# Row mixing with the mixed rows as standing operand: the projection leaves its result by row, and GpSimd adds the bias to the returning x

### What does this kernel compute?

```python
def _L1_conv_ref(x, Wqk, bqk, Wv, bv, Wproj, bproj):    # x: B=1, F=64, T=128, D=128; H = 4 heads
    scale = 1.0 / jnp.sqrt(jnp.asarray(D, x.dtype))
    xm = jnp.mean(x, axis=2)
    qk = (xm @ Wqk + bqk).reshape(B, F, H, D, 2)
    q = qk[..., 0] * scale
    k = qk[..., 1] * scale
    scores = jnp.einsum('bfhd,bghd->bhfg', q, k) / TEMP
    w = jax.nn.softmax(scores, axis=-1)
    v = (x @ Wv + bv).reshape(B, F, T, H, D)
    out = jnp.einsum('bhfg,bgthd->bfthd', w, v)
    out = out.reshape(B, F, T, H * D)
    return out @ Wproj + bproj
...
x = x + _L1_conv_ref(_ln_c(x), L1_conv_Wqk, ...)
t = _to_tokens(x)
t = t + _L1_ffn_ref(_ln_t(t), ...)                       # 8 experts, follows the mixing
```

### What does the change do?

The projection swaps its operands: 128 columns of ZT (128 tokens of one head) stand, U passes, and the result lies with tokens on partitions, as x does. ScalarE's second copy, YT and the transposes go; VectorE adds the projection straight from PSUM, and its copy of group g+2 comes ahead of the addition of group g. The bias can no longer be ScalarE's per-partition bias: it becomes a row repeated on all partitions, made in `mix_weights` by a product with bv broadcast as standing operand and one VectorE addition, and GpSimd adds it to each quarter of x as that returns.

```diff
-    BV, BP = local("bv", [P, LH]), local("bp", [P, 1])
+    BV, BP = local("bv", [P, LH]), local("bp", [P, C])
...
-            nc.scalar.activation(CB[:, :], p_c[:, 0:1], ACT.Identity, bias=BP[:, :])
...
-            link(nc.vector.tensor_copy(W2[:, :], p_mean[:, 0:LH * F]))
+            nc.vector.tensor_copy(W2[:, :], p_mean[:, 0:LH * F])
+            link(nc.vector.tensor_tensor(CB[:, :], p_c[:, 0:C], BP[:, :], ALU.add))
...
-                nc.tensor.matmul(p_c[:, 0:1], WP[:, h, :], BV[:, h:h + 1], start=(h == 0), stop=(h == LH - 1))
+                nc.tensor.matmul(p_c[:, 0:C], BV[:, h:h + 1].to_broadcast([C, P]), WP[:, h, :], start=(h == 0), stop=(h == LH - 1))
...
+        @block.gpsimd
+        def _(pool):
+            for k in range(BACK):
+                tiles = slice(k * TILES // BACK, (k + 1) * TILES // BACK)
+                pool.wait_ge(x_back[k], 32)
+                nc.gpsimd.tensor_tensor(X[:, tiles, :], X[:, tiles, :], CB[:, :].unsqueeze(1).to_broadcast([P, TILES // BACK, C]),
+                                        ALU.add).then_inc(x_biased, 1)
...
-            def projected_out(g, u):
-                act.wait_ge(y_done, g + 1 + AHEAD)
-                after(act, t_done, g - 1 + AHEAD)
-                nc.scalar.activation(YT[:, u, :], py[u][:, :], ACT.Identity, bias=CB[:, :]).then_inc(y_out, 1)
...
-                    v.wait_ge(x_back[g // (N // BACK)], 32)
-                v.wait_ge(t_done, g + 1 + AHEAD)
+                    v.wait_ge(x_biased, g // (N // BACK) + 1)
+                v.wait_ge(y_done, g + 1 + AHEAD)
                 xg = X2[:, g * BANK:(g + 1) * BANK]
-                nc.vector.tensor_tensor(xg, pt[g % 2][:, :], xg, ALU.add).then_inc(added, 1)
+                nc.vector.tensor_tensor(xg, py[g % 2][:, :], xg, ALU.add).then_inc(added, 1)
...
-            for g in range(3):
+            for g in range(2):
                 mixed_out(g, g % 2)
             for g in range(N):
+                if g + 2 < N:
+                    mixed_out(g + 2, g % 2)
                 add(g)
-                if g + 3 < N:
-                    mixed_out(g + 3, (g + 3) % 2)
                 statistics(g)
...
-                for h in range(LH):
-                    last = nc.tensor.matmul(py[u][:, :], U[:, h, :], ZT[:, u, h, :], start=(h == 0), stop=(h == LH - 1))
+                pe.wait_ge(added, g - 2 + 1 + 2)
+                for k in range(GROUP):
+                    for h in range(LH):
+                        last = nc.tensor.matmul(py[u][:, k * C:(k + 1) * C], ZT[:, u, h, k * P:(k + 1) * P], U[:, h, :],
+                                                start=(h == 0), stop=(h == LH - 1))
                 last.then_inc(y_done, 1)
...
                 mix(i * 2 + 2, 0, i + 1)
-                turn(i * 2, 0)
                 project(i * 2 + 1, 1)
                 mix(i * 2 + 3, 1, i + 1)
-                turn(i * 2 + 1, 1)
                 project(i * 2 + 2, 0)
-            turn(N - 2, 0)
             project(N - 1, 1)
-            turn(N - 1, 1)
```

More of the change, by code:

```diff
@@ L2356, in load @@
                          (BQK[:, :, :], A["bqk"].rearrange("(h d k) -> d h k", h=LH, k=2)),
-                         (BV[:, :], A["bv"].rearrange("(h d) -> d h", h=LH)), (BP[:, :], A["bproj"].unsqueeze(1))):
+                         (BV[:, :], A["bv"].rearrange("(h d) -> d h", h=LH)), (BP[:, :], A["bproj"].partition_broadcast(P))):
             queue.dma_start(dst, src, allow_slow_non_contiguous=True).then_inc(w_in, 16)
@@ L2516, in mix_rows @@
         ZT = local("zt", [C, 2, LH, TG * F])
[L2517 to L2520, removed]
+        pz, py = [pbank(f"pz{k}") for k in range(4)], [pbank(f"py{k}") for k in range(2)]
+        z_done, za_out, zv_out, y_done, added, x_biased = (sem("mr_" + n) for n in ("z", "za_out", "zv_out", "y", "added", "x_biased"))
         block = ctx.enter_context(nc.Block())
@@ L2546, in mixed_out @@
                 last.then_inc(za_out, 1)
-            def projected_out(g, u):
-                act.wait_ge(y_done, g + 1 + AHEAD)
-                after(act, t_done, g - 1 + AHEAD)
-                nc.scalar.activation(YT[:, u, :], py[u][:, :], ACT.Identity, bias=CB[:, :]).then_inc(y_out, 1)
[L2553 to L2561, removed]
+            with act.Fori(0, N // 2) as i:
+                for u in range(2):
+                    mixed_out(i * 2 + u, u)
         @block.vector
@@ L2608, in project @@
                 pe.wait_ge(zv_out, g + 1)
-                for h in range(LH):
-                    last = nc.tensor.matmul(py[u][:, :], U[:, h, :], ZT[:, u, h, :], start=(h == 0), stop=(h == LH - 1))
-                last.then_inc(y_done, 1)
[L2613 to L2620, removed]
+                pe.wait_ge(added, g - 2 + 1 + 2)
[3 more added lines that the diff above has]
+                                                start=(h == 0), stop=(h == LH - 1))
+                last.then_inc(y_done, 1)
+            for counted in (z_done, y_done):
                 pe.sem_inc(counted, AHEAD)
@@ L2776, in metaformer @@
                 sb = in_scope(stage)
-                W2, U, CB = sb("W2", [P, LH * F]), sb("U", [C, LH, C]), sb("CB", [C, 1])
+                W2, U, CB = sb("W2", [P, LH * F]), sb("U", [C, LH, C]), sb("CB", [P, C])
                 XG = sb("XG", [2 * F, 2, MIX_T // 2, C])
```

### What did one profiled run look like?

The page is one execution under the profiler, slowest core; times in us unless marked ns, Lnnn a source line. Parts: engine busy times, 40 slices in busy tenths (PEclk is TensorE's granted clock), DMA queues, the critical chain, the costliest instruction groups (busy, mean ns, idle before and its releaser), DMA issues. The chain is left out here.

```text
span 1689.2 us, 31069 instructions
## 1 busy us (share of the span) xinstructions
PE 1458.6 (86%) x10510; PEld 1042.6 (62%) x10510; DVE 1291.0 (76%) x2787; ACT 864.5 (51%) x2416; POOL 748.2 (44%) x771
## 2 busy tenths in 40 slices
PE   4699999996969999948898988896576996899998
PEld 2588888884546666635676767774234553467677
DVE  6799989996998999566799999787984445665534
ACT  5599999997574444410254544313443324633330
POOL 3577777773110000047777777775562003900000
PEclk9799999998979999978999999998787998899999
DMA  9300000000001111163000000111456411245544
GB/s 312 131 2 0 0 0 0 0 0 1 26 25 77 64 66 76 51 170 10 9 10 9 8 8 8 9 9 47 190 163 155 108 37 26 96 159 177 170 159 151
DMA packets 75960, 114.79 MB, mean 68 GB/s; under 512 B 17712, under 2 KB 61664, under 8 KB 66656
## 3 DMA queue, kind: packets, MB, share of 16 engines
q1 hardware_dynamic: 63024, 93.62, 16.9%
q0 software_dynamic: 9984, 3.21, 3.1%
q10 hardware_dynamic: 2864, 16.85, 2.4%
HBM read 83.13 MB, written 30.52 MB: 67 GB/s over the span
## 5 line engine op out<-in xcount | busy, mean ns | idle before, releaser
L1283 POOL DMA_INDIRECT sb_ge_gs<-source_rows,sb_ge_idx x288 | 294.7, 1023 | 87.8 <-issue 86.2
L1715 PE MATMUL acc<-sb_ge_b,sb_ge_ol 128*128 128x320 f32 x576 | 185.2, 457 | 22.0 <-DVE sb_ge_b L1495 22.0
L485 ACT ACTIVATE sb_KC<-sb_KC,sb_neg_max 128x128 f32<-128x128 f32 x512 | 197.4, 390 | 0.0
L403 POOL TENSOR_TENSOR sb_bias<-sb_PB,sb_TT 128x1024 f32<-128x1024 f32 x64 | 151.5, 2367 | 0.0
L2247 ACT ACTIVATE sb_x_ht<-x_pu,sb_x_b 128x512 f32<-128x512 f32 x128 | 87.8, 687 | 123.6 <-PE x_pu L2257 123.6
L779 PEld LDWEIGHTS x_py<-sb_x_w,sb_ht 128*128 128x128 f32 x1024 | 124.1, 195 | 40.6 <-ACT sb_ht L719 21.2
L1715 PEld LDWEIGHTS acc<-sb_ge_b,sb_ge_ol 128*128 128x128 f32 x576 | 105.1, 197 | 57.2 <-DVE sb_ge_b L1495 25.8
L763 PE MATMUL x_pu<-sb_TT,sb_x_w 128*128 128x512 f32 x256 | 125.3, 614 | 15.9 <-ACT sb_ht L719 14.5
L2277 PEld LDWEIGHTS x_py<-sb_x_w,sb_x_ht 128*128 128x128 f32 x1024 | 122.9, 193 | 22.0 <-issue 17.6
L779 PE MATMUL x_py<-sb_x_w,sb_ht 128*128 128x128 f32 x1024 | 130.3, 281 | 0.0
L2277 PE MATMUL x_py<-sb_x_w,sb_x_ht 128*128 128x128 f32 x1024 | 127.4, 279 | 1.1 <-DVE sb_x_ht L2319 0.9
(11 more groups left out here) (444 smaller groups left out, 3511.0 us busy)
## 6 DMA issues: line engine op xcount, KB each, us to landing
sb_x_wide<-gate_rows SPq DMA_DIRECT2D x30, 1024.0 KB, 7.4
expert_rows<-sb_y ACTq DMA_DIRECT2D x16, 1024.0 KB, 3.9
sb_ce_y<-expert_rows SPq DMA_DIRECT2D x12, 1024.0 KB, 8.0
sb_ge_gs<-source_rows,sb_ge_idx POOLq DMA_INDIRECT x288, 2.4
sb_z_edges<-in_L_conv_z SPq DMA_DIRECT2D x4, 1024.0 KB, 9.0
sb_TT<-scaled_mask SPq DMA_DIRECT2D x4, 1024.0 KB, 10.3
sb_z_edges<-in_L_ffn_edge_index SPq DMA_DIRECT2D x2, 2048.0 KB, 10.4
sb_TT<-expert_rows SPq DMA_DIRECT2D x4, 1024.0 KB, 10.6
```

Source lines behind the costliest of these rows:

```text
L403: nc.gpsimd.tensor_tensor(BM[:, s % 2, :, :], PB[:, :, :], MB[:, s * T:(s + 1) * T].unsqueeze(1).to_broadcast([P, HEADS, T]), ALU.add).the ...
L485: last = nc.scalar.activation(PR[:, b % 2, h, :], LG[:, b % 2, at, :], ACT.Exp, bias=NM[:, b % 2, at:at + 1], accum_out=SM[:, b % 2, h:h + 1])
L1283: pool.indirect_dma_start(GS[:, j, k, :], None, SRC_T, bass.IndirectOffsetOnAxis(ap=IDX[:, j, k:k + 1], axis=0))\
L1715: last = nc.tensor.matmul(ACC[:, q, 0:WIN * PART], OL[:, j % 2, c * CHUNK + k, :], B[:, c, k, :, :].rearrange("p x w -> p (x w)"), start=F ...
```

### What were the times without the change?

| | |
|---|---|
| median of 3 runs | 1688.09 us (1686.77 to 1689.62) |
| profiled execution | 1691.01 us, span 1689.2 us |
| TensorE busy, whole span | 1458.6 us (86%) |
| VectorE, ScalarE, GpSimd busy, whole span | 1291.0, 864.5, 748.2 us |
| first mix to last addition of `mix_rows` | 1305.50 to 1406.03 us of the span |
| 1340 to 1350: TensorE, VectorE, ScalarE, GpSimd busy | 10.00, 4.55, 3.55, 0.00 us |
| VectorE, last copy of `mix_weights` | 1301.78 us, 0.42 us long |
| issuing of the first two quarters of x, end of `mix_weights` | from 1299.75 us, 4.46 us long |
| a transfer of 512 KB of the returning x, issue to landing | 6.8 us median |
| GpSimd addition of 128x2048 elements in an earlier stage (line 2056) | 3.94 us |

### What was predicted before the run?

The prediction took TensorE, never resting, to bound the row mixing stage. Periods gain 6.4 us and the drain 2.7, less 0.3 for added work: 8.8 us, giving 1679.3 us, between 1676.5 and 1683.5.

### What happened to the run time?

The kernel needs nearly the same time, 0.39% less.

With the change the kernel takes 1680.45 us (median of 11 runs, 1678.84 to 1687.21) against 1688.09 us before (11 runs on the same chips, 1685.64 to 1691.99). The ratio is 0.9961, with a 95% interval from 0.9946 to 0.9976; by that interval the kernel is 4.1 to 9.1 us faster.

A forecast was written before the change was run, and what follows sets the result against it.

The forecast's parts named there:

- Another standing operand every 128 columns keeps its loading hidden: Row mixing projection on TensorE: 32 passes of 128 columns at 0.111 us, operand loading hidden, as in the expert stage.
- the projection would cost nearly the same as before: Row mixing, each group: the swapped projection takes 3.56 us on TensorE against 3.53 us before.
- The case in which each loading of 0.19 us would stand free: Row mixing projection: 32 passes would be 6.1 us, 2.6 us more per group, kernel about 1721 us; chance of slower 0.04.
- The period falls by 0.46 us: Row mixing loop: TensorE's period per group falls from 5.95 to about 5.5 us; 14 of 16 groups gain, 6.4 us.
- the turning: Row mixing, each group: turning the projection's result back costs TensorE 0.49 us, which the change takes off its list.
- The drain: End of row mixing: without two trips through ScalarE and two turnings, the end comes 2.7 us sooner.
- The other engines are well under half busy: Row mixing: VectorE, ScalarE and the transfers are well under half busy, so TensorE's list of work sets the stage's time.
- What is added lies beside the path: Row mixing: GpSimd's four additions of about 4 us each and VectorE's bias row of some 0.3 us lie off the path.
- the 0.3 us set aside for it: Row mixing: allowance of 0.3 us lost for GpSimd's additions and VectorE's bias row together.

### Why the kernel got faster, and why by less than forecast

**The cause.** In the loop of the row mixing stage TensorE waits for no other engine, and the change takes four transposes of each of the 16 groups off its list; the new form of the projection gives a third of that back. That is what the change gains in the loop: with just those transposes put back into the changed kernel, writing to banks that nobody reads, the kernel took 0.999 times the time before (0.9976 to 1.0004), the period rose from 5.70 to 6.09 us and the stage from 94.3 to 100.5 us. (The old period was 5.95 us: the transposes took 0.39 us, the new projection takes 0.13 us more than the old. With the transposes back, the 13 periods were thus 1.77 us longer than in the old kernel, and the whole came out level with it because its end was 2.15 us shorter.) The rest comes at the end of the stage, where the pipeline drains: from the projection of group 14 to the last addition the old kernel needed 10.05 us and the new one 7.45 us. With the transposes back and ScalarE's second copy still away it was 7.90 us, so 2.15 us of the 2.60 come from the chain behind the projections, and the other 0.45 us from four transposes that no longer stand between the last two. The old kernel's rows have 2.18 us for that: twice 0.74 us from the start of ScalarE's copy to the transposes that follow it (1399.72 to 1400.46 and 1404.59 to 1405.33), and 0.70 us from the last transposes to the last addition (1405.33 to 1406.03). Together the stage fell from 100.56 to 94.32 us; the kernel went from 1688.09 to 1680.45 us, a ratio of 0.9961 (0.9946 to 0.9976).

**Another standing operand every 128 columns keeps its loading hidden: right.** The forecast was 32 passes at 0.111 us, read from the expert stage, where the same shape runs. They came at 0.112 us. That the projection would cost nearly the same as before did not hold, as the next step shows. The case in which each loading of 0.19 us would stand free, for about 1721 us, did not occur.

**The period falls by 0.46 us: wrong, it fell by 0.25 us.** The step that failed is the sum for one group: its terms for the turning and for the projection were each mis-sized by 0.10 us, to the same side. It took the turning as 0.49 us, from the start of the first transposed pass to the start of the first projecting pass, and set 32 pure passes, 3.56 us, against a projection of 3.53 us. The 0.49 us holds 0.11 us that is not the turning's: the loading of the projection's first operand, which ran behind the last transpose. It stays when the transposes go, and now stands free. And the old 3.53 us holds a seam of about 0.09 us towards the next mix, which the new projection has as well, while 32 x 0.111 us does not. By starts of loadings, the count that has neither fault, the turning took 1330.53 - 1330.14 = 0.39 us, the old projection 1328.22 - 1324.58 = 3.64 us and the new one 1322.57 - 1318.80 = 3.77 us: 0.39 - 0.13 = 0.26 us. The 0.13 us lies in the passes: 8 at 0.43 us, the spacing of the old projection's loadings, are 3.44 us, and 32 at 0.112 us are 3.58. Over 14 groups the forecast was 6.4 us; 13 periods and the start of the stage gave 3.31 + 0.33 = 3.64 us.

**Why that first loading stands free.** The mix has operands of 64 rows, the projection and the transposes have 128. At each change of height TensorE does not load ahead: 0.51 us lie between the last loading of a mix and the first of the projection, where one pass would be 0.216 us, and 0.31 us the other way, where one pass would be 0.11 us. With all the waits of the loop's projection taken away the two numbers and the period of 5.70 us stayed. With the mix done at 128 rows, the waits all in place, the seams shrank to one pass (0.21 and 0.11 us), and the period was the bare sum of its passes, 7.03 us. (Full height also ended the running of two passes side by side; the runs do not separate the two.) The Trainium skill says on its page "TensorEngine Tiling (Array Packing)", section "Tiling Modes", that changing the tiling mode drains TensorE. The runs here agree: the loadings come about 0.30 and 0.20 us later than one pass would bring them. About 0.1 us of that comes back inside the mix, whose second pair of loadings follows the first by 0.11 instead of 0.22 us; at the bare pace of their passes, 8 pairs at 0.216 us and 32 passes at 0.112 us, a mix and a projection would take 5.31 us, so by this estimate the two changes cost 0.39 us of the 5.70. Both changes stood in the old kernel too, the first with the transposes as the first work on 128 rows: 1330.14 - (1328.22 + 1.60 - 0.19) = 0.51 us.

**The drain: right.** Without the two trips through ScalarE and the two turnings the end of the stage was to be 2.7 us shorter; it became 2.60 us shorter.

**The other engines are well under half busy: not quite so, but it cost nothing.** In the old kernel VectorE was busy for 4.55 of the 10 us from 1340 us and for 5.32 of the 10 from 1330 and from 1360, and the transfers' share was 0.59 from 1340 to 1350. TensorE still waited for none of them.

**What is added lies beside the path: right, and the 0.3 us set aside for it were not needed.** GpSimd's four additions took 4.5 us each, where 4 had been forecast, and the first quarter of x was ready at 1306.56 us, while the first addition that reads it started at 1314.43 us. The bias row cost VectorE 0.28 us ahead of the stage, and the time from the last copy of the mixing weights to the first mix was 3.69 us before (1301.78 to 1305.47) and 3.76 us after (1296.52 to 1300.28). In the trace of the kernel with the waits of the loop's projection taken away, which makes the same bias row, it was 1.96 us, so it does not go by the bias row: in all three the first mix came 1.1 to 1.3 us after the issuing of x's first quarters had ended.

So the stage gained 6.24 us where 8.8 us were forecast. The time of 1680.45 us stayed inside the range of 1676.5 to 1683.5 us and near the 1679.3 us named, and part of that is luck: the medians differ by 7.64 us, 1.4 us more than the stage gained, and single runs of the changed kernel lie up to 8.4 us apart.

### What carries over to other kernels?

Where one engine never rests, count its list by one kind of event that follows without overlap, and change nothing but the entries that go: for TensorE the starts of loadings. From one start of a pass to another the count takes in a loading that belongs to the piece of work behind it (0.49 us for the transposes here, where their own share was 0.39). Work that is taken from between two pieces also hid something of its neighbours; ask what stands free once it is gone. Swapping the operands so that a product leaves its result in the layout of its consumer is worth the transposes it saves and the copy it takes out of the drain, less what the new shape costs more even with its loadings hidden (here 0.13 of 0.39 us a group).

### What did the runs show of the hardware that was not expected?

- A change from operands of 64 rows to 128 and back cost about 0.4 us of a period of 5.70 us, an estimate from the paces of the passes, and the waits beside it added nothing. At 128 rows throughout, the period was the bare sum of its passes.
- Taking the waits out of the loop's projection, ahead of passes of 0.11 us, changed nothing: they were satisfied by then (the copies that the projection at 1318.80 us reads had ended by 1314.51 us), and the period stayed at 5.70 us.
- Two passes of 64 rows and 256 columns run side by side: sixteen took 1.60 us of loadings, where sixteen of 128 rows, with half of the rows multiplied by zeros, took 3.33 us. That outweighs the price of the changes: the period was 7.03 us at full height and 5.70 us with them.
